# Graph attention and neighbour mean on one core: adjacency tiles loaded as half tiles across all partitions, one half in each cycle

## The chip, the cores and the metric

The kernel runs on one core of a Trainium2 chip. The metric is device time in microseconds (us) of that core; less is better. TensorE is called PE, VectorE DVE, ScalarE ACT, GpSimd POOL and SyncE SP, as in the profile.

## What is computed

Two layers over 4096 nodes of width 512, both with the same 4096 x 4096 adjacency (int32, zero or one):

```python
# layer 0: 8 heads of 64; q from x, k and v given
h = relu(layernorm(x))
scores = q @ k.T                              # q = h * 64**-0.5, per head, 4096 x 4096
scores = where(adj > 0, scores, -9e15)
x = x + softmax(scores) @ v
# layer 1
h = relu(layernorm(x))
keep = adj > 0, the first 64 of each row
nb = (keep @ h) / max(count, 1)
x = x + leaky(h @ W_line.T + b_line) + leaky(nb @ W_nb.T + b_nb)
```

Each of the 8 heads needs the adjacency as an additive mask, and layer 1 needs it once more.

## The kernel before

The program has three stages, one after the other: `attention_inputs` (normalise, transpose the queries, write them to the scratch tensor `q_scr`), `attention` (all heads), `aggregate` (layer 1).

**Attention** works in steps of 256 query rows (`ROWS`), two 128-row blocks. A step has 8 tiles of 32 query rows (`QT`) against all 4096 keys, and since a row of keys is cut into 4 ranges of 1024 (`TW`), one tile fills 128 partitions: partition 32a + i holds query i and range a. A **cycle** does two tiles; 4 cycles are a step, 8 cycles (`CPP`) a pair of steps. There are 512 cycles, 64 for each head. What a cycle does, with its lines:

- PE: scores into `ps` (L386), transposes of a quarter of the weights (L406), products with v (L439).
- DVE: for each tile, `ps` plus mask into `pr` and the row maximum into `cmax` (L700); the maximum over the four ranges into `top` (L499); transposes of the tiles of the cycle before (L496).
- POOL: four small copies that bring `cmax` together in `laid` (L653), and after `top` four that spread it to `nmax` (L658). ACT's exponentials (L539) wait for `nmax`.

**The mask** is bf16, one [128, 4096] tensor for each 128-row block of the adjacency (an adjacency tile, 32 of them), laid out like `pr`: partition 32a + i, and column group j (0 to 3) of 1024 holds query row 32j + i. It has 4 buffers. During head 0, the first 64 cycles, the masks are made: POOL loads an adjacency tile from `in_adj` with a cast of int32 to bf16 into `adj_raw` (which lies over the tensor `weights`, so the profile names it so), DVE turns it into mask values (`convert`, L148), and SP stores the mask to `mask_scr` (L155). Later heads load the mask from there and make nothing. `adj_raw` has two buffers, used in turn by even and odd tiles.

A convert does **half** a tile, columns b * 2048 and on (so column groups 2b and 2b + 1), and there is one in each cycle of head 0: in pair p and cycle k it is tile 4p + 2 + k // 2, half k % 2. On DVE it stands at a cycle's end, ahead of the next cycle's L700. Tiles 0 and 1 are loaded and converted in `attention_inputs`.

A **load** (`MaskSteps.load`, L139) before the change is a whole tile in four DMAs, one for each range a. Each writes 32 partitions:

```python
for a in range(RANGES):
    pool.dma_start(self.c.adj_raw[QT * a:QT * a + QT, k % 2, :].rearrange("i (j c) -> i j c", c=TW),
                   adj[bass.ds(t * P, P), a * TW:(a + 1) * TW].rearrange("(j i) c -> i j c", i=QT))
```

`adjacency` on POOL waits until both halves of tile t - 2 are converted, since they share the buffer, and then loads tile t. `first_pair` calls it after every second cycle: tile t goes out after POOL's copies of cycle 2t - 6, counted from the start of attention, and its halves are converted in cycles 2t - 4 and 2t - 3. A convert waits for all four DMAs of its tile (`s_adj`), whichever half it is.

The order on each engine is that of the code; there is no scheduler. POOL's DMAs use one queue (q0), SP's another (q1); both run on the same 16 DMA engines.

Of the kernel before, what the change touches and what calls it, by code (L numbers as in the profile page):

```python
# [14 lines left out]
P = 128  # L15
# [4 lines left out]
NB = N // P  # L20
RB = 2
ROWS = RB * P
RANGES = 4
QT = P // RANGES
TW = N // RANGES
KW = TW // 2
TILES = ROWS // QT
TPB = TILES // RB
# [98 lines left out]
class MaskSteps:  # L127


    def __init__(self, c, sem):  # L130
        self.c = c
        self.s_adj = [sem(f"s_adj{b}") for b in range(2)]
        self.s_conv = sem("s_conv")
        self.s_mask = [[sem(f"s_mask{k}{b}") for b in range(2)] for k in range(MPP)]

    def load(self, pool, adj, t, k):

        for a in range(RANGES):
            pool.dma_start(self.c.adj_raw[QT * a:QT * a + QT, k % 2, :].rearrange("i (j c) -> i j c", c=TW),  # L139
                           adj[bass.ds(t * P, P), a * TW:(a + 1) * TW].rearrange("(j i) c -> i j c", i=QT))\  # L140
                .then_inc(self.s_adj[k % 2], 16)

    def convert(self, dve, p, k, b):

        cols = slice(b * (N // 2), (b + 1) * (N // 2))
        dve.wait_ge(self.s_adj[k % 2], 16 * RANGES * (MPP // 2 * p + k // 2 + 1))
        ge(dve, self.s_mask[k % MPP][b], 16 * (p + k // MPP))
        dve.tensor_scalar(self.c.mask[k % MPP][:, cols], self.c.adj_raw[:, k % 2, cols], 0, NEG,  # L148
                          ALU.is_le, ALU.mult).then_inc(self.s_conv, 1)
# [9 lines left out]
def attention_inputs(nc, ctx, c, x, adj, x2t, v, q_scr, mask_scr):  # L159
# [37 lines left out]
    with nc.Block() as block:  # L197
        @block.sync
        def _(sp):
            rows = x.rearrange("(t p) c -> p t c", p=P)  # L200
            for g, (first, end) in enumerate(GROUPS):
                sp.dma_start(xs[:, first:end, :], rows[:, first:end, :]).then_inc(s_x[g], 16)
            steps = q_scr.rearrange("(g e j) d n -> j e d g n", e=2, j=SPH)
            for j in range(SPH):
                for e in range(RB):
                    sp.wait_ge(s_qt[e], j + 1)
                for e in range(2):
                    sp.dma_start(steps[j, e], qt[e * DH:(e + 1) * DH, j % QB].rearrange("d g b n -> d g (b n)"))\
                        .then_inc(s_q[j % QB], 16)
            for b in range(QB):  # L210
                sp.wait_ge(s_q[b], 32 * SPH // QB)

        @block.vector
        def _(dve):
            def factors(g):

                first, end = GROUPS[g]
                cols = slice(first, end)
                done = end + 6 * g
                dve.wait_ge(s_x[g], 16)  # L220
                for t in range(first, end):
                    dve.bn_stats(stats[:, t, :], xs[:, t, :]).then_inc(s_stats, 1)
                for t in range(first, end):
                    dve.wait_ge(s_stats, t + 1)
                    dve.bn_aggr(mv[:, t, :], stats[:, t, :]).then_inc(s_ln, 1)
                dve.wait_ge(s_ln, done)
                dve.tensor_scalar(var[:, cols], mv[:, cols, 1], EPS, None, ALU.add).then_inc(s_var, 1)
                dve.wait_ge(s_std, g + 1)
                refine_rstd(dve, var[:, cols], std[:, cols], rstd[:, cols], tmp[:, cols], tmp2[:, cols], s_ln, done)
                dve.tensor_scalar(scale[:, cols], rstd[:, cols], DH ** -0.5, None, ALU.mult).then_inc(s_ln, 1)  # L230
                dve.wait_ge(s_ln, done + 6)
                dve.scalar_tensor_tensor(shift[:, cols], mv[:, cols, 0], -1.0, scale[:, cols], ALU.mult, ALU.mult)\
                    .then_inc(s_scale, 1)

            factors(0)
            for g, (first, end) in enumerate(GROUPS):
                if g + 1 < LG:
                    factors(g + 1)
                for t in range(first + 1, end, 2):
                    copied(dve, t)  # L240
                    m = (t - (NB - 4 * PRE_MASKS)) // 2
                    if m >= 0:
                        masks.convert(dve, 0, m // 2, m % 2)

        @block.scalar
        def _(act):
            def deviations(g):

                cols = slice(*GROUPS[g])
                act.wait_ge(s_var, g + 1)  # L250
                act.activation(std[:, cols], var[:, cols], ACT.Sqrt).then_inc(s_std, 1)

            deviations(0)
            for g, (first, end) in enumerate(GROUPS):
                act.wait_ge(s_scale, g + 1)
                for t in range(first, end):
                    ge(act, s_ht, t - 1)
                    act.activation(hd[:, t % 2, :], xs[:, t, :], ACT.Relu, bias=shift[:, t:t + 1],
                                   scale=scale[:, t:t + 1]).then_inc(s_h, 1)
                    if t % 2 == 1:  # L260
                        copied(act, t - 1)
                    if t == (first + end) // 2 - 1 and g + 1 < LG:
                        deviations(g + 1)

        @block.tensor
        def _(pe):
            pe.wait_ge(c.s_ident, 2)
            for t in range(NB):
                pe.wait_ge(s_h, t + 1)
                ge(pe, s_qt[t % 2], t // 2)  # L270
                for g in range(HP):
                    last = pe.matmul(pt[:, t % 2, g, :], hd[:, t % 2, g * P:(g + 1) * P], c.ident[:, :],
                                     is_transpose=True, start=True, stop=True)
                last.then_inc(s_ht, 1)

        @block.gpsimd
        def _(pool):
            pool.memset(c.ident[:, :], 0.0).then_inc(c.s_ident, 1)
            pool.wait_ge(c.s_ident, 1)
            pool.affine_select(out=c.ident[:, :], in_=c.ident[:, :], compare_op=ALU.not_equal, fill=1.0,  # L280
                               base=0, pattern=[[-1, P]], channel_multiplier=1).then_inc(c.s_ident, 1)

            pool.memset(c.fold[:, :], 0.0).then_inc(c.s_ident, 1)
            pool.memset(c.side[:, :], 0.0).then_inc(c.s_ident, 1)
            quarters = [c.side[:, QT * g:QT * g + QT] for g in (0, 2, 3)]
            for n, (tile, width, base) in enumerate([(c.fold[:, :], DH, 0), (c.fold[:, :], DH, -DH)]
                                                    + [(quarter, QT, -QT * r) for quarter in quarters
                                                       for r in range(RANGES)]):
                pool.wait_ge(c.s_ident, 4 + n)
                pool.affine_select(out=tile, in_=tile, compare_op=ALU.not_equal, fill=1.0,  # L290
                                   base=base, pattern=[[-1, width]], channel_multiplier=1).then_inc(c.s_ident, 1)
            pool.wait_ge(s_x[LG - 1], 16)
            masks.load(pool, adj, 0, 0)
            for half in range(2):
                pool.dma_start(c.k_st[0][half * DH:(half + 1) * DH], key_halves(x2t, slice(0, DH))[half])\
                    .then_inc(s_k0, 16)
            pool.dma_start(c.v_st[0][:, :, :], v[0]).then_inc(s_v0, 16)
            masks.load(pool, adj, 1, 1)
            pool.wait_ge(s_k0, 32)
            pool.wait_ge(s_v0, 16)  # L300

# [17 lines left out]
def attention(nc, ctx, c, adj, x2t, v, q_scr, mask_scr, att_scr, layer_1):  # L319
# [9 lines left out]
    def sem(name):  # L329
        return ctx.enter_context(nc.semaphore(name))  # L330
# [45 lines left out]
    with nc.Block() as block:  # L376
# [249 lines left out]

        @block.gpsimd
        def _(pool):
            def adjacency(t, k):

                pool.wait_ge(masks.s_conv, 2 * (t - 1))
                passed(pool, s_pool_passed)
                masks.load(pool, adj, t, k)

            def load_head(h, e):

# [25 lines left out]
                for k in range(CPP):  # L662
                    cycle(p, k)

            def first_pair(p, count=MPP):

                for k in range(CPP):
                    cycle(p, k)
                    if k % 2 == 0 and (not isinstance(p, int) or p > 0 or k > 0):
                        m = (k - 2) // 2 % MPP  # L670
                        q = p if k > 0 else p - 1
                        t = MPP * q + PRE_MASKS + 2 + m
                        if not isinstance(t, int) or t < NB:
                            adjacency(t, PRE_MASKS + m)

            for t in range(PRE_MASKS, PRE_MASKS + 2):
                adjacency(t, t)
            load_head(1, 1)
            for p in range(2):
                first_pair(p)  # L680
# [476 lines left out]
```

## Time and profile before

| | us |
|---|---|
| median of 3 runs | 3222.39 (3222.23 to 3226.79) |
| the profiled execution, its own time | 3224.99 |
| its span, first to last instruction | 3223.3 |
| head 0, from the first convert in attention (88.3) to the last (418.7) | 330.4 |
| heads 1 to 7, to about 2417 | about 2000 |

The profile's page gives each engine's busy share, the span in 40 slices, and the costliest groups of instructions. Durations are from one execution. Behind an instruction's group stands how long its engine sat idle ahead of it and what ended that idle time ("releaser"); "issue" there means that nothing in the profile shows what was waited for. "DMA share" is the busy share of the core's 16 DMA engines, summed over packets; where packets overlap it can pass 1. GB/s and the sizes of loads count bytes as written, which for the cast are half of those read.

### The profile page before, as it was taken

The page shows a single profiled execution, that of the slowest core. Times are in us where ns is not written, and L with a number is a line of the kernel's source. Part 1 is how long each engine was busy: PE and PEld are TensorE (multiplying, and loading weights), DVE is VectorE, ACT ScalarE, POOL GpSimd, SP SyncE. Part 2 cuts the span into 40 slices and gives each one's busy share as a digit, 9 for nine tenths or more (in the row PEclk, how much of TensorE's full clock was granted, in tenths as well). Part 3 has the DMA queues.
Part 4 walks back from the last instruction along what each step waited for, and adds up shares of the span by engine and source line. Part 5 has one row for each costly group of instructions (what it writes and reads, how often), then busy time and mean ns, then how long its engine had stood idle before and what let it go on. Part 6 is the DMA issues. An engine that isn't in the chain of part 4 may idle for free. (4 is left out here: it accounts for less than half of the span.)

```text
span 3223.3 us, 90306 instructions
## 1 busy us (share of the span) xinstructions
PE 3056.2 (95%) x31488; PEld 1611.1 (50%) x31488; DVE 2867.1 (89%) x4696; ACT 1921.3 (60%) x3384; POOL 898.5 (28%) x4400
## 2 busy tenths in 40 slices
PE   3798899999999999999999999999997997899999
PEld 2243344444444444444444444444443443788887
DVE  5798899999999999999999999999995665899996
ACT  4455566666666666666666666666663222455554
POOL 1454533333333333233333333333331000111110
PEclk9899999999999999999999999999998998999999
DMA  8989954334433433343343334333332342888885
GB/s 266 228 199 199 198 189 155 130 129 146 142 132 125 158 131 134 123 156 129 130 156 130 130 130 156 130 131 132 131 126 63 104 115 75 169 182 180 179 182 123
DMA packets 312408, 477.54 MB, mean 148 GB/s; under 512 B 184400, under 2 KB 225360, under 8 KB 282448
## 3 DMA queue, kind: packets, MB, share of 16 engines
q1 hardware_dynamic: 280016, 389.61, 38.2%
q0 software_dynamic: 32128, 83.90, 13.3%
q8 instruction: 228, 3.74, 0.5%
q14 instruction: 36, 0.29, 0.0%
HBM read 406.32 MB, written 67.11 MB: 147 GB/s over the span
## 5 line engine op out<-in xcount | busy, mean ns | idle before, releaser
L539 ACT ACTIVATE pr<-pr,nmax 128x1024 f32<-128x1024 f32 x1024 | 1168.3, 1142 | 797.4 <-POOL nmax L658 797.4
L700 DVE CUSTOM_DVE_ANT_0 pr<-ps,mask 128x1024 f32<-128x1024 f32 x1024 | 1203.6, 1211 | 32.1 <-PE ps L386 20.6
L386 PE MATMUL ps<-k_st,q_st 64*32 64x512 f32 x16384 | 1025.5, 605 | 65.4 <-DVE cmax L700 42.0
L496 DVE STREAM_TRANSPOSE pr<-pr 128x768 f32<-128x768 f32 x1024 | 988.2, 965 | 2.3 <-ACT pr L539 2.2
L439 PE MATMUL po<-pr,v_st 128*64 128x256 f32 x6144 | 743.3, 384 | 4.1 <-DVE pr L496 4.1
L653 POOL COPY laid<-cmax 32x2 f32<-32x2 f32 x2048 | 358.8, 175 | 1297.8 <-DVE cmax L700 1224.5
L439 PEld LDWEIGHTS po<-pr,v_st 128*64 128x64 f32 x6144 | 408.5, 137 | 215.0 <-issue 45.2
L386 PEld LDWEIGHTS ps<-k_st,q_st 64*32 64x32 f32 x16384 | 251.1, 106 | 520.7 <-issue 517.9
L658 POOL COPY nmax<-top 32x2 f32<-32x2 f32 x2048 | 379.8, 185 | 241.3 <-DVE top L499 178.6
L406 PEld LDWEIGHTS pt<-ident,pr 128*128 128x128 f32 x2048 | 215.9, 141 | 437.8 <-issue 432.8
L1112 PE MATMUL p_o<-y_hi,keep_t 128*128 128x512 f32 x1024 | 401.2, 392 | 33.4 <-ACT keep_t L1070 33.4
L1112 PE MATMUL p_o<-y_lo,keep_t 128*128 128x512 f32 x1024 | 400.7, 391 | 0.0
L406 PE MATMUL pt<-ident,pr 128*128 128x128 f32 x2048 | 337.3, 287 | 2.0 <-ACT pt_sb L546 2.0
L1025 DVE TENSOR_TENSOR_SCAN keep<-edge 128x4096 bf16<-128x4096 bf16 x32 | 278.1, 8692 | 36.7 <-DMA turned<-keep 13.3
L546 ACT ACTIVATE pt_sb<-pt 128x512 f32<-128x512 f32 x512 | 293.5, 573 | 5.8 <-PE pt L406 5.8
L1070 ACT ACTIVATE keep_t<-turned 128x1024 fp32r<-128x1024 bf16 x128 | 136.0, 1063 | 205.4 <-PE p_o L1112 198.5
L439 PE MATMUL po<-pt_sb,v_st 128*64 128x256 f32 x2048 | 249.2, 385 | 0.0
L1091 POOL DMA_DIRECT2D weights<-mask_scr x128 | 70.3, 551 | 637.3 <-DVE keep L1033 365.7
L1112 PEld LDWEIGHTS p_o<-y_hi,keep_t 128*128 128x128 f32 x1024 | 193.9, 189 | 75.1 <-ACT keep_t L1070 34.6
L923 PE MATMUL pl<-weights,ht 128*128 128x512 f32 x512 | 229.0, 601 | 0.0
L1112 PEld LDWEIGHTS p_o<-y_lo,keep_t 128*128 128x128 f32 x1024 | 193.7, 189 | 40.4
L539 ACT ACTIVATION_READ_ACCUMULATOR pr<-pr,nmax 128x1 f32 x1024 | 190.9, 186 | 0.0
(74 smaller groups left out, 1561.6 us busy)
## 6 DMA issues: line engine op xcount, KB each, us to landing
mask<-mask_scr SPq DMA_DIRECT2D x224, 1024.0 KB, 5.0
weights<-in_adj POOLq DMA_DIRECT2D x128, 256.0 KB, 7.4
mask_scr<-mask SPq DMA_DIRECT2D x64, 512.0 KB, 6.5
weights<-mask_scr POOLq DMA_DIRECT2D x128, 256.0 KB, 6.1
q_st<-q_scr SPq DMA_DIRECT2D x256, 64.0 KB, 4.5
q_scr<-qt SPq DMA_DIRECT2D x32, 256.0 KB, 3.8
k_st<-in_x2t POOLq DMA_DIRECT2D x16, 512.0 KB, 7.4
v_st<-in_v POOLq DMA_DIRECT2D x8, 1024.0 KB, 10.9
```

Source lines behind the costliest of these rows:

```text
L386: last = pe.matmul(ps[QT * r:QT * r + QT, m, half, :], q_st[dims, a, QT * j:QT * j + QT], c.k_st[e][dims, r, :], start=True, stop=True)
L406: last = pe.matmul(pt[:, m, y, :], pr[a][:, 2 * w + m, XW + y * P:XW + (y + 1) * P], c.ident[:, :], is_transpose=True, start=True, stop=True)
L439: last = pe.matmul(po[half * DH:(half + 1) * DH, a, 0:ROWS], values[:, BK * w + x + half, :], moving, start=w == 0 and x == 0, stop=w == B ...
L496: dve.transpose(columns, columns).then_inc(s_xt, 1)
L539: act.activation(pr[a][:, j, :], pr[a][:, j, :], ACT.Exp, bias=nmax[:, (k - 1) % 2, m:m + 1], accum_out=rsum[:, a, j:j + 1]).then_inc(s_ex ...
L546: act.activation(pt_sb[:, a, 2 * w:2 * w + 2, :, :], pt[:, :, :, :], ACT.Copy).then_inc(s_pt, 1)
L653: last = pool.tensor_copy(laid[:, r, :], cmax[QT * r:QT * r + QT, k % 2, :])
L658: last = pool.tensor_copy(nmax[QT * r:QT * r + QT, k % 2, :], top[:, :])
L700: return dve.tensor_tensor_reduce(out=out, in0=scores, in1=mask, scale=1.0, scalar=LOWEST, op0=ALU.add, op1=ALU.max, accum_out=top)
L923: last = pe.matmul(dst[:, b, :], ht[:, b, k, :], weights[:, n, k, :], start=k == 0, stop=k == KB - 1)
L1025: dve.tensor_tensor_scan(keep[:, b, :], edge[b][:, :], edge[b][:, :], -float(KEEP), ALU.add, ALU.min).then_inc(s_seen, 1)
L1112: last = pe.matmul(p_o[:, i, :], keep_t[:, g % 2, m, :], y[:, G * g + m, :], start=(g == 0 and m == 0 and s == 0), stop=(g == NG - 1 and m ...
```

## The change

Three things change together, all on the adjacency tiles.

1. A load is of half a tile, in two DMAs, one for each column group j. Each takes 32 whole adjacency rows (512 KB in one piece of memory) and writes one column group of all 128 partitions. A tile still takes four DMAs.
2. Each half has a semaphore of its own. A convert waits for the two DMAs of its half alone. A load of half b of tile t waits for the convert of half b of tile t - 2 alone.
3. `first_pair` loads one half after each cycle. In pair p and cycle k it is tile 4p + 4 + k // 2, half k % 2, which is the half that shares its place with the one DVE converts in that same cycle. Half 0 of tile t goes out in cycle 2t - 8 and half 1 in cycle 2t - 7; they are converted in cycles 2t - 4 and 2t - 3 as before.

```diff
@@ MaskSteps
-        self.s_adj = [sem(f"s_adj{b}") for b in range(2)]
+        self.s_adj = [[sem(f"s_adj{k}{b}") for b in range(2)] for k in range(2)]
...
-        for a in range(RANGES):
-            pool.dma_start(self.c.adj_raw[QT * a:QT * a + QT, k % 2, :].rearrange("i (j c) -> i j c", c=TW),
-                           adj[bass.ds(t * P, P), a * TW:(a + 1) * TW].rearrange("(j i) c -> i j c", i=QT))\
-                .then_inc(self.s_adj[k % 2], 16)
+    def load(self, pool, adj, t, k, b):
+
+        for j in range(TPB // 2 * b, TPB // 2 * b + TPB // 2):
+            pool.dma_start(self.c.adj_raw[:, k % 2, j * TW:(j + 1) * TW],
+                           adj[bass.ds(t * P + j * QT, QT), :].rearrange("i (a c) -> a i c", c=TW))\
+                .then_inc(self.s_adj[k % 2][b], 16)
...
-        dve.wait_ge(self.s_adj[k % 2], 16 * RANGES * (MPP // 2 * p + k // 2 + 1))
+        dve.wait_ge(self.s_adj[k % 2][b], 16 * (TPB // 2) * (MPP // 2 * p + k // 2 + 1))
@@ attention, gpsimd
-            def adjacency(t, k):
-
-                pool.wait_ge(masks.s_conv, 2 * (t - 1))
+            def adjacency(t, k, b):
+
+
+                pool.wait_ge(masks.s_conv, 2 * (t - 2) + b + 1)
                 passed(pool, s_pool_passed)
-                masks.load(pool, adj, t, k)
+                masks.load(pool, adj, t, k, b)
...
                 for k in range(CPP):
                     cycle(p, k)
-                    if k % 2 == 0 and (not isinstance(p, int) or p > 0 or k > 0):
-                        m = (k - 2) // 2 % MPP
-                        q = p if k > 0 else p - 1
-                        t = MPP * q + PRE_MASKS + 2 + m
-                        if not isinstance(t, int) or t < NB:
-                            adjacency(t, PRE_MASKS + m)
+                    t = MPP * p + PRE_MASKS + 2 + k // 2
+                    if not isinstance(t, int) or t < NB:
+                        adjacency(t, PRE_MASKS + k // 2, k % 2)
```

On POOL, the start of attention before: tiles 2 and 3 (8 DMAs), head 1's keys and values, then cycles 0 to 3 with the load of tile 4 in cycle 2.

```order
19 L139 DMA weights<-in_adj 32x4x1024 x8
20 L641 DMA k_st<-in_x2t 64x4x512 x2
21 L643 DMA v_st<-in_v 128x2048
22 L653 COPY laid<-cmax 32x2 x4
23 L658 COPY nmax<-top 32x2 x4
24 L653 COPY laid<-cmax 32x2 x4
25 L658 COPY nmax<-top 32x2 x4
26 L653 COPY laid<-cmax 32x2 x4
27 L658 COPY nmax<-top 32x2 x4
28 L139 DMA weights<-in_adj 32x4x1024 x4
29 L653 COPY laid<-cmax 32x2 x4
30 L658 COPY nmax<-top 32x2 x4
```

The same place after (line numbers behind the edit are three higher):

```order
19 L139 DMA weights<-in_adj 128x1x1024 x8
20 L644 DMA k_st<-in_x2t 64x4x512 x2
21 L646 DMA v_st<-in_v 128x2048
22 L656 COPY laid<-cmax 32x2 x4
23 L661 COPY nmax<-top 32x2 x4
24 L139 DMA weights<-in_adj 128x1x1024 x2
25 L656 COPY laid<-cmax 32x2 x4
26 L661 COPY nmax<-top 32x2 x4
27 L139 DMA weights<-in_adj 128x1x1024 x2
28 L656 COPY laid<-cmax 32x2 x4
29 L661 COPY nmax<-top 32x2 x4
30 L139 DMA weights<-in_adj 128x1x1024 x2
```

Tile 4's first half stands behind cycle 0 and its second behind cycle 1, where the whole tile stood behind cycle 2. Each DMA still moves 128 pieces of 1024 elements.

On DVE, the end of head 0's cycles 2 to 5 before, with the semaphores that a convert waits for (`s_adj0`: even tiles, all four DMAs):

```order
97 L148 TENSOR_SCALAR mask<-weights 128x2048 [waits s_adj1]
...
105 L148 TENSOR_SCALAR mask<-weights 128x2048 [waits s_adj1]
...
113 L148 TENSOR_SCALAR mask<-weights 128x2048 [waits s_mask00,s_adj0,s_masked]
...
121 L148 TENSOR_SCALAR mask<-weights 128x2048 [waits s_mask01,s_adj0,s_masked]
```

And after (the second digit of `s_adj` is the half):

```order
97 L148 TENSOR_SCALAR mask<-weights 128x2048 [waits s_adj10]
...
105 L148 TENSOR_SCALAR mask<-weights 128x2048 [waits s_adj11]
...
113 L148 TENSOR_SCALAR mask<-weights 128x2048 [waits s_mask00,s_adj00,s_masked]
...
121 L148 TENSOR_SCALAR mask<-weights 128x2048 [waits s_mask01,s_adj01,s_masked]
```

DVE's order is unchanged; only what its converts wait for is.

## Rows read from the trace of the kernel before

**Rows 1.** the page: busy us, share of the span and instructions by engine

```profile
PE 3056.2 (95%) x31488; PEld 1611.1 (50%) x31488; DVE 2867.1 (89%) x4696; ACT 1921.3 (60%) x3384; POOL 898.5 (28%) x4400
```

**Rows 2.** stretches: busy us by engine, PE clock, DMA share, GB/s: head 0, then head 1 on

```profile
core 0: us, PE busy (x) PEld busy (x) DVE busy (x) ACT busy (x) POOL busy (x), PEclk, DMA share, GB/s
88.30:418.70 330.40, 284.06 (x3222) 123.32 (x3224) 286.58 (x487) 176.69 (x333) 162.10 (x587) 0.94 0.90 204
438.00:1000.00 562.00, 560.68 (x7046) 267.99 (x7031) 536.76 (x911) 383.22 (x724) 179.88 (x1007) 1.00 0.40 138
```

**Rows 3.** head 0, DVE's groups by line: busy, mean ns, idle before and its releaser

```profile
L700 DVE CUSTOM_DVE_ANT_0 pr<-ps,mask 128x1024 f32<-128x1024 f32 x118 | 138.9, 1210 | 0.0
...
L148 DVE TENSOR_SCALAR mask<-weights 128x2048 bf16<-128x2048 bf16 x60 | 39.7, 662 | 35.5 <-DMA weights<-in_adj 22.1 <-issue 13.5
...
L499 DVE TENSOR_REDUCE top<-laid 32x2 f32<-32x8 f32 x59 | 8.8, 149 | 8.4 <-POOL laid L653 0.7
```

**Rows 4.** head 0, DVE in time: start us, us, converts of tiles 16 to 18, both halves

```profile
248.57 0.69 DVE L148 TENSOR_SCALAR mask<-weights 128x2048 bf16<-128x2048 bf16 x1 [2.77 <-DMA weights<-in_adj]
...
253.55 0.64 DVE L148 TENSOR_SCALAR mask<-weights 128x2048 bf16<-128x2048 bf16 x1
...
258.64 0.65 DVE L148 TENSOR_SCALAR mask<-weights 128x2048 bf16<-128x2048 bf16 x1
...
270.26 0.78 DVE L148 TENSOR_SCALAR mask<-weights 128x2048 bf16<-128x2048 bf16 x1 [1.66 <-DMA weights<-in_adj]
```

**Rows 5.** the same place, POOL in time: copies, and the load of tile 18

```profile
252.89 1.34 POOL L658 COPY nmax<-top 32x2 f32<-32x2 f32 x4 [0.35 <-DVE top L499]
256.64 0.82 POOL L653 COPY laid<-cmax 32x2 f32<-32x2 f32 x4 [2.40 <-DVE cmax L700]
257.81 0.83 POOL L658 COPY nmax<-top 32x2 f32<-32x2 f32 x4 [0.35 <-DVE top L499]
258.72 2.31 POOL L139 DMA_DIRECT2D weights<-in_adj  x4
261.75 0.82 POOL L653 COPY laid<-cmax 32x2 f32<-32x2 f32 x4 [0.71 <-DVE cmax L700]
```

**Rows 6.** DMA queues in 125 to 400 us, and issues with median us to landing

```profile
q0 software_dynamic: 14198, 25.87, 63.4%
q1 hardware_dynamic: 10560, 27.99, 26.7%
...
weights<-in_adj POOLq DMA_DIRECT2D x100, 256.0 KB, 7.2
mask_scr<-mask SPq DMA_DIRECT2D x50, 512.0 KB, 6.3
```

**Rows 7.** DMA strip of 236 to 246 us, 40 bins of 0.25 us

```profile
DMA  0000029844989954799999998999999998999999
GB/s 21 0 0 0 0 33 66 49 33 57 156 115 164 147 49 66 213 287 360 434 385 320 213 221 180 229 213 197 221 205 213 172 164 139 156 180 205 279 369 352
```

**Rows 8.** start of attention, DVE in time: converts of tile 3 and tile 4

```profile
98.73 0.69 DVE L148 TENSOR_SCALAR mask<-weights 128x2048 bf16<-128x2048 bf16 x1 [0.47 <-DMA weights<-in_adj]
...
114.69 0.69 DVE L148 TENSOR_SCALAR mask<-weights 128x2048 bf16<-128x2048 bf16 x1 [6.00 <-issue]
```

**Rows 9.** start of attention, POOL in time: loads of tiles 2 and 3, keys, tile 4

```profile
76.55 4.35 POOL L139 DMA_DIRECT2D weights<-in_adj  x8 [43.75 <-POOLq L197]
80.89 1.24 POOL L641 DMA_DIRECT2D k_st<-in_x2t  x2
...
98.31 2.30 POOL L139 DMA_DIRECT2D weights<-in_adj  x4
```

**Rows 10.** the 5 us ahead of the 114.69 convert, columns as in rows 2

```profile
110.00:115.00 5.00, 1.47 (x14) 0.71 (x10) 0.32 (x1) 1.68 (x4) 0.88 (x2) 0.87 1.11 206
```

More of the change, by code:

```diff
@@ L131, in __init__ @@
         self.c = c
-        self.s_adj = [sem(f"s_adj{b}") for b in range(2)]
+        self.s_adj = [[sem(f"s_adj{k}{b}") for b in range(2)] for k in range(2)]
         self.s_conv = sem("s_conv")
         self.s_mask = [[sem(f"s_mask{k}{b}") for b in range(2)] for k in range(MPP)]
-    def load(self, pool, adj, t, k):
-        for a in range(RANGES):
-            pool.dma_start(self.c.adj_raw[QT * a:QT * a + QT, k % 2, :].rearrange("i (j c) -> i j c", c=TW),
-                           adj[bass.ds(t * P, P), a * TW:(a + 1) * TW].rearrange("(j i) c -> i j c", i=QT))\
-                .then_inc(self.s_adj[k % 2], 16)
+    def load(self, pool, adj, t, k, b):
[3 more added lines that the diff above has]
+                .then_inc(self.s_adj[k % 2][b], 16)
     def convert(self, dve, p, k, b):
         cols = slice(b * (N // 2), (b + 1) * (N // 2))
-        dve.wait_ge(self.s_adj[k % 2], 16 * RANGES * (MPP // 2 * p + k // 2 + 1))
+        dve.wait_ge(self.s_adj[k % 2][b], 16 * (TPB // 2) * (MPP // 2 * p + k // 2 + 1))
         ge(dve, self.s_mask[k % MPP][b], 16 * (p + k // MPP))
@@ L292, in _ @@
             pool.wait_ge(s_x[LG - 1], 16)
-            masks.load(pool, adj, 0, 0)
+            for b in range(2):
+                masks.load(pool, adj, 0, 0, b)
             for half in range(2):
@@ L297, in _ @@
             pool.dma_start(c.v_st[0][:, :, :], v[0]).then_inc(s_v0, 16)
-            masks.load(pool, adj, 1, 1)
+            for b in range(2):
+                masks.load(pool, adj, 1, 1, b)
             pool.wait_ge(s_k0, 32)
@@ L663, in pair, with first_pair @@
                     cycle(p, k)
-            def first_pair(p, count=MPP):
+            def first_pair(p):
                 for k in range(CPP):
                     cycle(p, k)
-                    if k % 2 == 0 and (not isinstance(p, int) or p > 0 or k > 0):
-                        m = (k - 2) // 2 % MPP
-                        q = p if k > 0 else p - 1
-                        t = MPP * q + PRE_MASKS + 2 + m
-                        if not isinstance(t, int) or t < NB:
-                            adjacency(t, PRE_MASKS + m)
+                    t = MPP * p + PRE_MASKS + 2 + k // 2
+                    if not isinstance(t, int) or t < NB:
+                        adjacency(t, PRE_MASKS + k // 2, k % 2)
             for t in range(PRE_MASKS, PRE_MASKS + 2):
-                adjacency(t, t)
+                for b in range(2):
+                    adjacency(t, t, b)
             load_head(1, 1)
```

## The prediction

> **What bounds the kernel now.** The page says only that PE (95%) and DVE (89%) are the busy engines [rows 1], a mean over stages that differ, so I went next to the table of stretches [rows 2]. From head 1 on PE is busy 560.68 of 562.00 us with a DMA share of 0.40. Nothing of the adjacency is loaded there, and the change can't touch it. In head 0 PE is busy 284.06 of 330.40 us and DVE 286.58, and the DMA share is 0.90. All that the change can move is in or ahead of head 0, about a tenth of the kernel.
>
> Who waits in head 0 is in DVE's groups by line [rows 3]. L148, the convert, is the one place where DVE stands idle for long: 35.5 us ahead of 60 converts, 22.1 of it put down to the adjacency loads. The other 13.5 us has no releaser. I count it as loads too: it stands ahead of the same converts, always a tile's first half, as at 114.69 [rows 8], and the other waits of a convert (mask stores of four tiles before, its own maxima) are long over. L499's waits for POOL come to 0.7 us.
>
> Is DVE's idle time the stage's? One idle stretch (0.55 us) ends as the first convert begins at 88.31, and 35.0 us lie between it and the last at 418.69, 59 cycles on. So (330.4 - 35.0) / 59 = 5.007 us is DVE's cycle without a wait. Tiles 16 to 18 in time say the same: 248.57 to 253.55 is 4.98, on to 258.64 is 5.09, and the two cycles up to 270.26 are 11.62 less a wait of 1.66, so 9.96 [rows 4]. PE and ACT have less to do in a cycle than that: ACT is busy 176.69 us in 59 cycles (3.0 each), and heads 1 to 7 take about 2000 / 448 = 4.5 us per cycle with all of PE's work in them. DVE is the chain of head 0, and a wait taken off L148 moves all that follows by as much.
>
> **Why the convert waits.** Tile 18's load goes out on POOL at 258.72 [rows 5] and its first convert starts at 270.26 after 1.66 us of waiting [rows 4]. It was due at 268.60, 9.9 us after the issue, and the tile took 11.5. It shares the DMA engines with the mask stores: in 125 to 400 us q0 has 63.4% and q1 26.7% for 100 load DMAs, 25 tiles [rows 6]. Per tile that is 0.634 x 275 / 25 = 7.0 us of all sixteen engines for the load and 2.9 us for q1's stores and small traffic, 9.9 in all. Two cycles of DVE are 10.0. The engines aren't short of time, but with one tile in flight they stand idle between loads: the strip has about 1.2 us at zero before tile 16's load begins [rows 7].
>
> **The change, part by part.**
>
> *Lead.* A half now goes out as soon as its place is free, in the cycle that converts the same half two tiles before, and is due four cycles on: 4 x 5.007 = 20.0 us after that convert's start. Less the convert (0.66 us, rows 3) and two issues (2.31 / 2 = 1.2 us, rows 5), 18.1 us are left from last issue to use. Now it is 9.9 us from first issue, for a whole tile. The 11.5 us that a tile takes fits with 6 us over. So in the settled part no convert should wait, if the DMA engines keep up.
>
> *Keeping up.* If nobody waits, DMA work per tile is 9.9 us by the shares against 10.0 of DVE. But shares overstate the work: they sum overlapping packets and pass 1 (1.11, rows 10). By bytes: a tile is 4 x 0.262 MB, and the strip's plateau with q0 alone is 197 to 229 GB/s [rows 7], so about 5.0 us; its mask is 1.05 MB, which at that strip's peak of 434 GB/s is 2.4 us, and with some 0.7 us for query and output traffic a tile costs 8.1 us. The two bounds are 8.1 and 9.9 of 10.0. I take 9, nearer to neither, and allow 0.1 us of leftover waiting per tile, 3 us over the 28 tiles from tile 4 on.
>
> *Start of attention.* Tiles 2 and 3 and head 1's keys and values go out at once, and tile 4 at 98.31 [rows 9]. The DMA engines are full all the way to the 6.00 us wait at 114.69 [rows 8, 10]. An earlier issue doesn't help here: tile 4 stands behind the keys in the same queue. What helps is waiting for half a tile, half of 7.0 = 3.5 us sooner; but the small waits before it (0.55 and 0.47) go too, so DVE comes 1.0 us sooner. Of these 7.0 us, 3.5 stay.
>
> *DMA form.* As many DMAs, pieces and bytes. A load now reads one 512 KB piece and writes all partitions, where it read a column of 128 rows and wrote 32 partitions. The trace has no cast load of the new form. I take the price unchanged, 7.0 us per tile, since pieces and bytes are those of rows 6. The bound below is 5.0, the plateau of rows 7. Above, the slow bins of that same load (33 to 164 GB/s before the plateau, some 90 in the mean of the first ten) would give 11 us if a whole tile went so; 8.1 us is where the gain ends (rival 2). `attention_inputs`, whose two tiles load beside the query stores, moves with the price: between -4 us at 5.0 and +2 us at 8.1.
>
> *POOL.* Before, four DMAs every second cycle; now two in each: 1.2 us a cycle, the same sum. A new wait stands ahead of them, for the convert of the same cycle. Queued behind it are the next cycle's `laid` copies, and behind those `top` and ACT's exponentials. Take the worse case: POOL is free at 257.81 + 0.83 = 258.64, the convert ends at 259.29, the DMAs would be issued by 260.5, and `laid` isn't wanted until 261.75, when the next maxima are there [rows 4, 5]. 1.2 us to spare; in the other cycle (nmax done at 254.23, convert at 254.19, `laid` at 256.64) the same. If a convert waits, DVE's next maxima wait with it, so the cover holds. Cost nothing. Without that cover it would be up to 0.65 us a cycle, 39 us in all.
>
> *SP.* Stores wait for converts as before. Nothing added.
>
> **Sum.** DVE waits 35.5 us now and would wait 3.5 + 3 = 6.5: 29 us less. The profiled execution took 3224.99 us and would take 3196.0. That is 2.6 above the median of the runs, so on the median scale 3222.4 - 29 = **3193.4 us**, 0.9% faster. If all of L148's waiting went, with 2 us in the stage before, it would be 3222.4 - 37.5 = 3185.
>
> [...]
>
> **The rivals.**
>
> 1. *The DMA engines become the bound.* The upper figure, 9.9 of 10.0, is right, or landings stretch as more is in flight. Then converts still wait, in small pieces. For: share 0.90 with a tenth of the time lost in waits. Against: the plateau shows that the sixteen move more when they are given more (213 GB/s behind 33 to 66). Half the gain: about 3208, between 3203 and 3216.
>
> 2. *Loads take more engine time, and it comes out even.* At 8.1 instead of 7.0 us per tile (+16%), 8.1 + 2.9 = 11.0 us per tile, which is what two cycles take now (275 / 25 = 11.0), waits included. Then the lead only moves the wait: 3216 to 3229.
>
> [...]
>
> 4. *Loads become cheaper.* Contiguous reads on all partitions come down to the plateau, 5.0 us per tile. Then keys and tile 4 land sooner, and `attention_inputs` gains too: 3178 to 3185.
>
> **How the numbers follow.** Forecast (3185 to 3203) 0.63; rival 1 0.16; rival 2 0.08 (two thirds of it within 0.2%, the rest beyond on the slower side); rival 3 0.07; rival 4 0.06. A measurement of this kernel can tell about 0.2%, 6.4 us, from no change. Faster by more is the forecast, rivals 1 and 4: 0.85. Within it 0.05. Slower 0.10. For 8 in 10 the range takes the forecast, most of rival 1 and the near part of rival 4: 3183 to 3213. What is left out is the far part of rival 1 (0.02), rivals 2 and 3 and a little of rival 4.
>
> **What would show it.** In the profile after: L148's idle time in head 0 falls from 35.5 to under 10 us, and what is left stands at tile 4; the last convert comes at about 390 instead of 418.7, with cycles of 5.0 us; the head 0 stretch has a higher DMA share per us and PE's mean clock above 0.94, since its long gaps go; L499's waits for POOL stay under 2 us; q0's engine time for 100 load DMAs stays near 0.634 x 275 = 174 us of the sixteen. Heads 1 to 7 and the aggregate keep their length. [...]

## The result, and the profile after

| | before | after |
|---|---|---|
| median, us | 3223.23 (3222.23 to 3226.79, 4 runs) | 3202.23 (3197.01 to 3207.34, 4 runs) |
| ratio | | 0.9917, 95% interval 0.9893 to 0.9941 |
| profiled execution, its own time, us | 3224.99 | 3197.01 |

A second set of runs of the same kernel, taken beside runs of the kernel before that took 3227.65 us, gave 3202.10 us and a ratio of 0.9925 (0.9913 to 0.9937). So the change saves 21 to 26 us, 0.8%, where 29 us were forecast.

The first place to look is DVE's groups in head 0, as in [rows 3] but from 84 to 420 us (line numbers behind the edit are one to three higher: L701 is the old L700, L501 the old L499):

```profile
L701 DVE CUSTOM_DVE_ANT_0 pr<-ps,mask 128x1024 f32<-128x1024 f32 x132 | 155.4, 1208 | 13.9 <-PE ps L388 13.9
...
L148 DVE TENSOR_SCALAR mask<-weights 128x2048 bf16<-128x2048 bf16 x60 | 38.7, 645 | 11.3 <-issue 7.7 <-DMA weights<-in_adj 3.6
...
L501 DVE TENSOR_REDUCE top<-laid 32x2 f32<-32x8 f32 x65 | 9.7, 149 | 10.7 <-POOL laid L656 2.9
```

The convert L148 waits 11.3 us where it waited 35.5. L701's 13.9 us is nearly all the wait for the first scores, there before too (12.2 us in the same 84 to 420; the stretch of rows 3 starts behind it). L501's 2.9 us of waiting for POOL has to be set against 1.8 in that same stretch before. From the first convert to the last, which is the stretch of rows 3, it went from 0.7 to 1.8, so 1.1 us more by either.

Where the 11.3 us are, and what a settled stretch looks like, in DVE's order of time (start us, us):

```profile
91.91 0.69 DVE L148 TENSOR_SCALAR mask<-weights 128x2048 bf16<-128x2048 bf16 x1 [3.60 <-DMA weights<-in_adj]
...
96.89 0.64 DVE L148 TENSOR_SCALAR mask<-weights 128x2048 bf16<-128x2048 bf16 x1
...
106.73 0.64 DVE L148 TENSOR_SCALAR mask<-weights 128x2048 bf16<-128x2048 bf16 x1
...
119.42 0.69 DVE L148 TENSOR_SCALAR mask<-weights 128x2048 bf16<-128x2048 bf16 x1 [7.70 <-issue]
```

```profile
244.46 0.64 DVE L148 TENSOR_SCALAR mask<-weights 128x2048 bf16<-128x2048 bf16 x1
...
249.56 0.65 DVE L148 TENSOR_SCALAR mask<-weights 128x2048 bf16<-128x2048 bf16 x1
...
254.49 0.64 DVE L148 TENSOR_SCALAR mask<-weights 128x2048 bf16<-128x2048 bf16 x1
```

All of it is at tile 2 (3.60) and tile 4 (7.70), answering to [rows 8]. From then on no convert waits at all, to the last of head 0's 60 at 394.06 us (418.69 before). The 59 cycles from 91.91 take 302.15 us, 294.45 without the one wait, 4.99 each.

The stretches, for [rows 2]: head 0, then 562 us of later heads.

```profile
91.90:394.10 302.20, 278.31 (x3224) 120.59 (x3226) 284.75 (x487) 174.33 (x329) 180.54 (x584) 0.97 1.05 221
412.00:974.00 562.00, 562.00 (x7090) 268.28 (x7077) 539.95 (x915) 385.18 (x725) 181.34 (x1016) 1.00 0.41 139
```

Head 0 now has a DMA share of 1.05 and 221 GB/s instead of 0.90 and 204; PE's clock mean is 0.97 instead of 0.94, in a stretch in which PE is busy 92% instead of 86%.

The queues, for [rows 6] (q0 carries the loads; packets, MB, share):

```profile
q0 software_dynamic: 53744, 26.90, 74.8%
q1 hardware_dynamic: 10855, 28.96, 31.6%
...
weights<-in_adj POOLq DMA_DIRECT2D x102, 256.0 KB, 9.5
```

102 load DMAs need 53744 packets, 527 each, where 100 took 14198, 142 each. Their engine time is 0.748 x 16 x 255 / 102 = 29.9 us each instead of 27.9, and the median DMA lands in 9.5 us instead of 7.2. What a convert waits for is the last landing of its group, counted from the group's first issue: in the median 11.2 us for a whole tile before (125 to 380 us), and 12.1 us for half a tile now. By shares a tile now costs (0.748 + 0.316) x 255 / 25.5 = 10.6 us of the sixteen engines, more than the 9.98 us of two cycles, and yet no convert waits: the share is a sum over packets and was no measure of what the engines could still do.

POOL at the settled place, for [rows 5]:

```profile
245.83 1.33 POOL L139 DMA_DIRECT2D weights<-in_adj  x2 [0.68 <-DVE mask L148]
247.56 0.82 POOL L656 COPY laid<-cmax 32x2 f32<-32x2 f32 x4 [0.40 <-DVE cmax L701]
248.73 0.83 POOL L661 COPY nmax<-top 32x2 f32<-32x2 f32 x4 [0.35 <-DVE top L501]
```

The convert ends at 244.46 + 0.64 = 245.10. POOL's first DMA starts at 245.83, 0.73 us later, and the two take 1.33 us (it was 2.31 for four). `laid` follows at 247.56, only 0.40 us after the DMAs' end at 247.16, and that time is put down to the maxima.

**Where the time went**, in the two profiled executions. The last convert is 24.6 us earlier; L148's waits give 24.2 of that. Heads 1 to 7, from the last convert to the last L700, are 2020.8 us before (the last L700 starts at 2439.5 us; the table ahead of the prediction has about 2417, too early) and 2016.6 after, 4.2 less, and the rest is 0.7 longer. Those 4.2 us aren't the change's: in the other traces below the same stretch lies between 2014.7 and 2019.2, in slower kernels as in faster ones. So the profiled pair (28.0 us) flatters the change, and the medians (21 and 26 us) are the better measure.

### The profile page after: what moved, and what is told of

Its sections match the earlier page's. It is cut to its first block and busy times, and to the rows that moved or that the text cites. A ratio compares the mean times of both kernels' runs of the same rounds, so it can differ in the third digit from the quotient of the medians.

```text
span 3195.2 us, 90356 instructions
## 1 busy us (share of the span) xinstructions
PE 3045.7 (95%) x31488; PEld 1605.7 (50%) x31488; DVE 2866.4 (90%) x4696; ACT 1921.5 (60%) x3384; POOL 919.6 (29%) x4400
## 5 line engine op out<-in xcount | busy, mean ns | idle before, releaser
L701 DVE CUSTOM_DVE_ANT_0 pr<-ps,mask 128x1024 f32<-128x1024 f32 x1024 | 1204.0, 1211 | 32.6 <-PE ps L388 19.4
```

Source lines behind the costliest of these rows:

```text
L701: return dve.tensor_tensor_reduce(out=out, in0=scores, in1=mask, scale=1.0, scalar=LOWEST, op0=ALU.add, op1=ALU.max, accum_out=top)
```

## The experiments

Ratios are to the kernel before, run at the same time on the same chip, each with its 95% interval. Medians of different sets of runs are compared through their ratios, as the kernel before itself came to 3223.03 and 3227.65 us in two of them. The three changes of the edit, form, halves and timing, are taken apart first.

**The new form alone** (`form_only`). Whole tiles in the old places, with the old waits:

```diff
-        for a in range(RANGES):
-            ... 32 partitions of range a, all four column groups
+        for j in range(TPB):
+            pool.dma_start(self.c.adj_raw[:, k % 2, j * TW:(j + 1) * TW],
+                           adj[bass.ds(t * P + j * QT, QT), :].rearrange("i (a c) -> a i c", c=TW))\
```

> The new DMA form alone: a whole tile in four DMAs of one column group each, all partitions, loaded every second cycle with the old waits. [...] Rival B (the new form is as good or better, the gain comes partly from it): L148 waits less than 30 us and the kernel takes under 3218.

Measured: 3275.81 us, ratio 1.0158 (1.0137 to 1.0179), 51 us slower by the ratio. Waits of head 0 (us in total, times, longest), then the queues:

```profile
DVE mask L148 <- DMA weights<-in_adj: 63.8, 11, 7.4
...
DVE mask L148 <- issue: 20.3, 4, 5.8
```

```profile
q0 software_dynamic: 41929, 20.87, 66.6%
...
weights<-in_adj POOLq DMA_DIRECT2D x80, 256.0 KB, 10.6
```

524 packets a DMA and a landing of 10.6 us (7.2 before): rival B is out, and the form is dearer than I had expected, which was 3248 us at most and up to 60 us of waits at L148. A whole tile is there 14.9 us after its first issue in the median, where it was 11.2. L148 waits 84.1 us, 48.6 more than before, which is the slowdown. For the transfers the form is a cost of the change, not a part of its gain.

**Halves with waits of their own, but no earlier issue** (`half_sems`). The changed kernel with the old cadence:

```diff
-                    t = MPP * p + PRE_MASKS + 2 + k // 2
-                    if not isinstance(t, int) or t < NB:
-                        adjacency(t, PRE_MASKS + k // 2, k % 2)
+                    if k % 2 == 0 and (not isinstance(p, int) or p > 0 or k > 0):
+                        ... t and m as before the change
+                            for b in range(2):
+                                adjacency(t, PRE_MASKS + m, b)
```

> The new DMA form and a wait for each half, but both halves of a tile issued together after every second cycle, as before the change. [...] Rival B (the DMAs are done one after the other, a half takes half the time): first halves land 3.5 us or more sooner, L148 waits under 35 us, 3220 to 3228.

Measured: 3255.98 us, ratio 1.008 (1.006 to 1.010).

```profile
DVE mask L148 <- DMA weights<-in_adj: 49.1, 11, 5.5
...
DVE mask L148 <- issue: 19.2, 4, 7.1
```

68.3 us, 16 less than with one wait for the tile, where I had expected 20 less and 3250 to 3262 us (its profiled execution, 3265.49 us, was the slowest of four). In the median the first half is there 12.6 us after the tile's first issue and the whole tile after 14.9, where halves done one after the other would be at about half and whole. So the DMAs of both halves run side by side, and rival B is out. What turns 3256 into 3202 is the one thing that this kernel lacks, the earlier issue. How much of that needs the waits by halves was not run: no kernel here issues early without them.

**The new timing with the old form** (`time_only`). Each half in four DMAs of 32 partitions:

```diff
-        for j in range(TPB // 2 * b, TPB // 2 * b + TPB // 2):
-            ... all partitions, one column group
+        w = TPB // 2
+        for a in range(RANGES):
+            pool.dma_start(self.c.adj_raw[QT * a:QT * a + QT, k % 2, w * b * TW:w * (b + 1) * TW]
+                           .rearrange("i (j c) -> i j c", c=TW),
+                           adj[bass.ds(t * P + w * b * QT, w * QT), a * TW:(a + 1) * TW]
+                           .rearrange("(j i) c -> i j c", i=QT)).then_inc(self.s_adj[k % 2][b], 16)
...
-        dve.wait_ge(self.s_adj[k % 2][b], 16 * (TPB // 2) * (MPP // 2 * p + k // 2 + 1))
+        dve.wait_ge(self.s_adj[k % 2][b], 16 * RANGES * (MPP // 2 * p + k // 2 + 1))
```

> The new timing and the half semaphores with the old DMA form: each half in four DMAs of 32 partitions, 64 pieces each, so 8 DMAs a tile. [...] POOL issues 4 DMAs of 0.54 us a cycle, 2.2 us, which in the tighter cycle ends at the time that laid is wanted; at most 0.3 us in every second cycle is lost, 0 to 9 us. Together 3188 to 3202, likely 3193, faster than the changed kernel's 3202. Rival B (the all-partition form is what makes the loads fast enough): waits remain in the settled part, over 3205.

Measured: 3220.95 us, ratio 0.9997 (0.9986 to 1.0008): nothing won, and neither the 3202 at most that I had expected nor rival B as it was put (over 3205 by converts that wait). Its waits, and `top`'s group over 88 to 418 us, the length of rows 3 (L150 is the convert, L503 `top`):

```profile
DVE top L503 <- POOL laid L658: 44.7, 57, 3.6
...
DVE mask L150 <- issue: 2.8, 1, 2.8
...
L503 DVE TENSOR_REDUCE top<-laid 32x2 f32<-32x8 f32 x59 | 8.8, 149 | 42.7 <-POOL laid L658 42.3
```

The converts wait 2.8 us in all, tile 4's, where I had expected about 3.5 there and under 1 at tile 2. The settled part has no wait, so rival B is out. But DVE now waits 44.7 us for POOL. The settled cycle shows why:

```profile
254.28 0.65 DVE L150 TENSOR_SCALAR mask<-weights 128x2048 bf16<-128x2048 bf16 x1
...
255.69 2.30 POOL L140 DMA_DIRECT2D weights<-in_adj  x4 [1.40 <-DVE mask L150]
...
258.03 0.83 POOL L658 COPY laid<-cmax 32x2 f32<-32x2 f32 x4
...
258.89 0.15 DVE L503 TENSOR_REDUCE top<-laid 32x2 f32<-32x8 f32 x1 [0.78 <-POOL laid L658]
```

The convert ends at 254.93, POOL's four DMAs start at 255.69 and end at 257.99, `laid` starts at 258.03 with no wait, and `top` stands 0.78 us behind. I had put the issue right behind the convert's end; the 0.76 us between them weren't in my sum. Nearly all of `top`'s 0.78 us is that delay. The gain moved from one wait to another: 33 us off the converts, and 34 us more of idle time ahead of `top` (42.7 us, where rows 3 has 8.4, most of it not POOL's), so the last convert starts at 418.02 us, where it was 418.69.

**The same, one cycle later, with late keys** (`shift_late`). If that reading holds, the cure is to issue each load a cycle later, when its convert is long over. Head 1's keys and values also go out later:

```diff
-                    t = MPP * p + PRE_MASKS + 2 + k // 2
+                    if isinstance(p, int) and p == 0 and k == 0:
+                        continue
+                    q, g = (p, k - 1) if k > 0 else (p - 1, CPP - 1)
+                    t = MPP * q + PRE_MASKS + 2 + g // 2
                     if not isinstance(t, int) or t < NB:
-                        adjacency(t, PRE_MASKS + k // 2, k % 2)
+                        adjacency(t, PRE_MASKS + g // 2, g % 2)
...
-            load_head(1, 1)
             for p in range(2):
...
+            load_head(1, 1)
             first_pair(SPH // 2 - 1)
```

> Old DMA form, half a tile in each cycle and late keys and values, as in the earlier kernel of that kind, but each load is issued one cycle later, so that POOL doesn't wait for the convert of the same cycle ahead of it. Theory (that kernel lost 0.8 us a cycle because the wait for the convert plus four issues of 0.54 us pass the time at which laid is wanted): top's waits for POOL fall from 44 us to under 6, a 128 KB load lands in 4.4 us with 14 us of lead, so no convert waits, and cycles are 5.0 us: last convert near 382, time 3183 to 3189, less than the changed kernel with late keys (3191). Rival (the four issues alone are too long for a cycle): top waits 15 us or more, over 3195.

Measured: 3190.98 us, ratio 0.9895 (0.9880 to 0.9911). `top`'s waits for POOL, here and then in `time_late` below, the kernel that has everything of this one but the shift:

```profile
DVE top L503 <- POOL laid L658: 5.5, 5, 2.5
```

```profile
DVE top L503 <- POOL laid L658: 44.3, 57, 3.7
```

```profile
247.94 2.10 POOL L140 DMA_DIRECT2D weights<-in_adj  x4
250.41 0.83 POOL L658 COPY laid<-cmax 32x2 f32<-32x2 f32 x4 [0.37 <-DVE cmax L706]
...
252.87 2.10 POOL L140 DMA_DIRECT2D weights<-in_adj  x4
255.34 0.83 POOL L658 COPY laid<-cmax 32x2 f32<-32x2 f32 x4 [0.37 <-DVE cmax L706]
```

44.3 us became 5.5, no convert waits, and `laid` waits 0.37 us for the maxima again: the four issues fit into a cycle when nothing stands ahead of them. That POOL's wait for the convert was what `time_only` lost by is shown. The time is 2 us above the expected band, the mechanism as expected.

**Late keys and values**, with either form (`time_late` on the kernel with the old form, `after_late` on the changed kernel). The edit is the move of `load_head(1, 1)` above.

> As the kernel with the old form and new timing, and head 1's keys and values are loaded ahead of head 0's last pair of steps instead of ahead of its first cycle. Theory (the wait at tile 4 is the queue behind the keys and values): the waits at tiles 2 and 4 go to under 1 us in all, and none appears at head 1's start, since 40 us are left for 2 MB. 3 to 5 us less than the kernel it is built on: about 3189. Rival (the wait at tile 4 is the DMA engines' total load at that time, stores and loads together): less than 1.5 us is won.

> The changed kernel with head 1's keys and values loaded ahead of head 0's last pair of steps. Theory: the 7.7 us wait at tile 4 goes, the 3.6 us at tile 2 stays (its load is ahead of the keys in the queue): 6 to 9 us less than the changed kernel, 3193 to 3197. [...]

Measured: 3218.53 us, 0.9989 (0.9978 to 1.0000), and 3191.11 us, 0.9905 (0.9890 to 0.9919). The first is 2.4 us less than `time_only`, with intervals that overlap, and far from the 3189 expected, which was built on the forecast of `time_only` that had failed. What it shows is in the waits: in `time_late` no convert waits any more. In the changed kernel with late keys:

```profile
DVE mask L148 <- DMA weights<-in_adj: 4.6, 1, 4.6
```

The wait at tile 4 is gone and the one at tile 2 stays, as the theory has it: tile 4's was due to the 2 MB of keys and values. Whether by their place in the queue or by the load that they put on the DMA engines isn't told apart, as the move takes both away. With the old form and the keys where they were, it was 2.8 us and tile 2's was 0; with the new form 7.7 and 3.6. This kernel is 11 us below the changed one by the medians (6 to 9 were expected), 4 to 6 by the ratios, and its converts wait 6.7 us less (11.3 less 4.6). It and `shift_late`, whose intervals overlap, are the fastest here. So the new DMA form isn't needed for the gain: with the issue a cycle later the old one does as well.

**One cycle less of lead** (`after_shift`), the changed kernel with the shift alone:

> The changed kernel with each load issued one cycle later, which leaves 3 cycles, 15 us, to the convert instead of 4. A load DMA of this form lands 9.5 us after its issue in the median. Theory A (the lead of four cycles has a margin of some 5 us in the settled part): few or no waits in the settled part, more at tile 4, 3200 to 3210. Theory B (the DMA engines are full and only the deep queue hides it): converts wait from tile 6 on, 15 us or more in all, over 3212.

Measured: 3199.82 us, ratio 0.9915 (0.9899 to 0.9930).

```profile
DVE mask L148 <- issue: 8.3, 1, 8.3
...
DVE mask L148 <- DMA weights<-in_adj: 4.6, 2, 4.2
```

8.3 us is tile 4, 4.2 tile 2, and the settled part has a single wait of 0.46 us. Theory A, at 0.2 us below its band. Three cycles of lead are just enough, as the one wait shows, so four have a margin, although the DMA share is over 1 (0.726 + 0.331).

**Two ranges to a DMA** (`range_pairs`). The changed kernel with late keys, and each load DMA cut in two by ranges, so that the outermost count of its source is 2:

```diff
+            for a in range(0, RANGES, 2):
+                pool.dma_start(self.c.adj_raw[QT * a:QT * (a + 2), k % 2, j * TW:(j + 1) * TW],
+                               adj[bass.ds(t * P + j * QT, QT), a * TW:(a + 2) * TW]
+                               .rearrange("i (a c) -> a i c", c=TW)).then_inc(self.s_adj[k % 2][b], 16)
```

> The changed kernel with late keys, each of its loads cut into two DMAs of two ranges (64 partitions, outermost source count 2 instead of 4). [...] POOL issues 4 DMAs of 0.6 to 0.7 us behind the convert's wait, which passes the time for laid by over 1 us a cycle: over 3250. Rival (the small packets come from how a piece is cut): half the packets of the changed kernel's DMA, about 264.

Measured, one run: 3242.28 us.

```profile
q0 software_dynamic: 91273, 22.92, 75.4%
...
weights<-in_adj POOLq DMA_DIRECT2D x174, 128.0 KB, 7.3
```

91273 / 174 = 525 packets in a DMA of half the bytes. The count didn't halve, so the rival is out. Of q0's packets in 125 to 380 us, each DMA has 63 of 2048 bytes and 461 of 4 bytes here, 128 and 399 in the changed kernel, 126 and 16 in the kernel before. Half the pieces of 2048 bytes, then, with more packets of 4 bytes beside them. What those are for, and which engines take a DMA's packets, no view tells. I had expected 528 and took such a count for a sign of how many engines a load runs on; the count fits, the engines were not shown. The time is 8 us under what I expected of it; `top` waits 63.3 us for POOL there.

**The changed kernel again** (`after_again`), for its spread:

> The changed kernel unedited, for a second trace and more times. Its four runs lay between 3197.0 and 3207.3, and the profiled one was the lowest. Theory (the spread is waiting at the start of attention, where two tiles, keys, values and stores share the DMA engines): the settled part again has no convert that waits, L148's waits are at tiles 2 and 4 alone, 8 to 20 us. Rival (DMA work per tile is so near to two cycles of DVE that waits come and go in the settled part): converts from tile 6 on wait too.

Measured: 3202.10 us (3201.53 to 3204.19), ratio 0.9925.

```profile
DVE mask L148 <- issue: 7.0, 1, 7.0
DVE mask L148 <- DMA weights<-in_adj: 4.1, 1, 4.1
```

11.1 us, the same two places, none in the settled part: the rival is out. But the theory's cause for the spread is too: this execution took 4.8 us more than the first profiled one, with the same waits. The last convert comes 1.3 us later (395.35), all of it from ahead of the first convert, heads 1 to 7 take 1.7 us more and the rest 1.9. What causes these is open.

## Why the prediction was right, and where not

**What bounds head 0**: right. The time that L148 no longer waits is the time that the last convert comes earlier, 24.2 and 24.6 us in the profiled pair. That the 13.5 us without a releaser were waits for loads too is borne out: they went with the others.

**Lead**: right. No convert waits in the settled part, in two traces, and with a lead of three cycles there is one of 0.46 us. I had allowed 3 us for leftovers; they are 0. The runs with the form alone (1.0158) and with the form and the waits by halves (1.0080) are slower than the kernel before, and only the earlier issue makes it faster.

**Keeping up**: the conclusion held, and the doubt about shares was right. The upper figure, 9.9 us by shares, was not a bound: it rose to 10.6 and no convert waited.

**Start of attention**: the step that failed. I had 3.5 us at tile 4 and nothing at tile 2, "half of 7.0", which takes the DMAs as done one after the other. They run side by side, so half a tile takes nearly the time of the whole (12.6 and 14.9 us in `half_sems`). Measured 7.7 and 3.6 us, 7.8 us more than the sum had. The sign to look for, under 10 us and all at tile 4, was missed with it. With the old form (`time_only`) the same places cost 2.8 and 0, near to what I had worked out.

**DMA form**: "I take the price unchanged" failed. Engine time rose by 7% (27.9 to 29.9 us a DMA), the median landing from 7.2 to 9.5 us, and a kernel with nothing but the form is 51 us slower. In the profiled pair all that was added stands on the packets of 4 bytes: from 125 to 380 us they took 0.3 us a DMA before and 3.6 after, and those of 2048 bytes 27.5 and 26.3. In `form_only` both were dearer, 3.8 and 30.1. In the changed kernel no convert waits in the settled part; the waits at the start are 11.3 us.

**Packets and landings**: the forecast's sum has no term for them. q0 has 527 packets a load DMA in the changed kernel, of which 128 are the pieces of 2048 bytes, with 42067 packets under 512 bytes between 125 and 380 us where there were 2704, and 525 in `range_pairs`. A whole tile came 3.7 us later in `form_only` (14.9 for 11.2), and a single DMA 2.3 us later in the median of the changed kernel (9.5 for 7.2). What I didn't do was to carry a later landing into the start of attention, where there is no lead to hide it. Rival 3 (0.07) stood for loads that run on few engines, always the same. No run shows how many engines a load runs on; what the runs showed in its place is settled cycles of 4.99 us and the packets and landings above.

**POOL**: "cost nothing" held, but barely: `top` waits 1.8 us for POOL from the first convert to the last, where under 2 was the sign set. I had 1.2 us to spare; there are 0.40 at most, because POOL takes 0.73 us from the convert's end to its first issue and 1.33 us for two issues, not 1.2. `time_only` spent that margin and lost all it had won. This is what the form is good for in the changed kernel, half a tile in two issues instead of four; `shift_late` gets the same room by issuing later.

**The sum**: L148's waits 6.5 forecast and 11.3 measured (+4.8), `top`'s waits 1.1 more, against 29 us. That leaves 23, between the 21 and the 26 of the two sets of runs. It comes out that near partly by luck: the start of attention cost 7.8 us more than forecast, and the 3 us allowed for the settled part took some of it back. 3202 us is 9 above the forecast's 3193.4, at the edge of its 3185 to 3203. `attention_inputs` went as the forecast has it, nearly unmoved: the first L700 starts 0.6 us later (83.6 to 84.2). No rival came about.

## What to carry to other kernels

Two things that look like one edit can have opposite signs: here the DMA form alone costs 51 us and the earlier issue pays for it. Waiting for half a transfer saves little when both halves are in flight together: 12.6 instead of 14.9 us here. Look at how many ready transfers a deeper lead leaves you before you judge by a DMA share near 1. And count the issuing engine's slack from the moment at which its wait is seen to pass, not from the end of what it waits for: those 0.7 to 0.8 us a cycle are most of what lies between `time_late` (0.9989) and `shift_late` (0.9895).

## What was not expected of the hardware

- A cast load of the changed kernel, whose source has an outermost count of 4, put 527 packets on the queue for 128 pieces; in `range_pairs`, with a count of 2, it was 525 for 64 pieces; in the kernel before, with 32, 142 for 128. All but the pieces are of 4 bytes, and took 3.6 us of engine time a DMA in the changed kernel.
- From the end of a convert on DVE to the start of the DMA on POOL that waited for it were 0.73 us in the changed kernel and 0.76 in `time_only`.
- The sum of the DMA shares stood at 1.06 over 255 us without a convert waiting for its load.
- Heads 1 to 7, untouched by all these edits, took 2014.7 to 2020.8 us from one trace to the next.
